# Two graph attention layers with products in three float32r parts: new orders on TensorE, ScalarE, VectorE and GpSimd, new PSUM banks, and no idle products

### What is the reference?

```python
# layer 0: 6 heads of 64, masked softmax attention
q, k, v = _heads(x @ Wq + bq), _heads(x @ Wk + bk), _heads(x @ Wv + bv)
scores = einsum('bhqd,bhkd->bhqk', q, k) / sqrt(64)
probs = softmax(scores + where(adj, 0.0, -9e15), axis=-1)
ctx = einsum('bhqk,bhkd->bhqd', probs, v)
x1 = layernorm(x + ctx @ Wf + bf)

# layer 1: 12 heads of 32, additive attention and a gate
h = einsum('bnd,ade->bane', x1, W)
th = tanh(h)
attn = (th @ w_src) + swapaxes(th @ w_dst, 2, 3)
attn = where(attn >= 0, attn, 0.2 * attn)
attn = softmax(where(~adj, -999.0, attn), axis=-1)
feat_out = elu(einsum('banm,bame->bane', attn, h) + b)
gate = sigmoid(x1 @ H_w.T + H_b)
out = layernorm(x1 + gate * feat_out + (1.0 - gate) * x1)
```

### What was edited?

All 20 idle products are gone, with the function that made them (those of the warm-up at the start stay). The lists of calls of TensorE, ScalarE, VectorE and GpSimd are permuted, the PSUM banks are assigned anew, and the pairs behind the TensorE calls follow the new banks. In the list of stores the first half of chunk 3 comes ahead of chunk 2. No operation is added or resized. GpSimd's marks stand first in its list, as before. The middle of the lists of ScalarE and of VectorE is left out below.

```diff
@@ -48,20 +48,20 @@
     BANK = {
         "first_q": ((0, 1, 2),),
         "first_k": ((3, 4, 5),),
-        "qk": ((), (6, 3, 4), (4, 2, 7), (7, 1, 5)),
-        "v": ((7, 2), (5, 0), (4, 7), (3, 6)),
-        "s0": ((0, 1), (6, 7), (6, 2), (1, 3)),
-        "s0_flip": ((1, 3), (0, 5), (1, 7), (3, 7)),
-        "context0": ((5, 6), (6, 2), (2, 1), (1, 4)),
-        "wf": ((1, 3), (6, 5), (6, 2), (7, 6)),
-        "x1_flip": ((3, 0), (5, 4), (5, 2), (6, 1)),
-        "h": ((2, 0), (5, 3), (3, 5), (3, 7)),
-        "h_flip": ((1, 6), (0, 2), (4, 7), (6, 1)),
-        "terms": ((6,), (6,), (4,), (4,)),
-        "logits": ((1, 4, 7, 3), (4, 5, 2, 4), (3, 7, 6, 1), (0, 4, 6, 1)),
-        "a1_flip": ((1, 7, 6, 1), (5, 2, 0, 4), (7, 5, 3, 6), (5, 3, 2, 0)),
-        "gate": ((0, 2), (0, 3), (2, 0), (4, 6)),
-        "pv1": ((0, 2), (7, 5), (1, 7), (4, 5)),
+        "qk": ((), (6, 7, 2), (3, 1, 7), (6, 4, 0)),
+        "v": ((4, 5), (3, 5), (1, 7), (0, 2)),
+        "s0": ((0, 1), (6, 0), (1, 2), (6, 4)),
+        "s0_flip": ((2, 4), (1, 7), (1, 7), (1, 5)),
+        "context0": ((0, 5), (2, 3), (7, 4), (5, 3)),
+        "wf": ((7, 0), (5, 2), (0, 1), (1, 2)),
+        "x1_flip": ((3, 0), (6, 1), (6, 0), (1, 6)),
+        "h": ((3, 6), (3, 6), (6, 0), (2, 4)),
+        "h_flip": ((5, 2), (7, 6), (5, 3), (7, 1)),
+        "terms": ((5,), (2,), (0,), (7,)),
+        "logits": ((3, 2, 4, 7), (5, 3, 4, 7), (6, 5, 3, 4), (6, 5, 3, 4)),
+        "a1_flip": ((1, 2, 4, 7), (0, 1, 6, 5), (2, 0, 7, 6), (3, 4, 6, 1)),
+        "gate": ((4, 7), (3, 7), (1, 5), (7, 5)),
+        "pv1": ((5, 3), (4, 0), (2, 0), (2, 7)),
     }
 
     ctx = ExitStack()
@@ -321,8 +321,8 @@
             exchange_in(3)
             store(0)
             store(1)
+            store_group(3, 0)
             store(2)
-            store_group(3, 0)
             store_group(3, 1)
 
             for c in range(CHUNKS):
@@ -426,25 +426,25 @@
             mark_rows(0)
             mark_rows(1)
             x_low(2)
+            x_low(3)
             sub0(0)
-            x_low(3)
+            biased_x(0)
+            low_half("wf")
             probs0(0)
             sub0(1)
-            low_half("wf")
-            biased_x(0)
-            probs0(1)
             biased_x(1)
             biased_x(2)
+            low_half("w1")
+            ones_beside_heads()
+            biased_x(3)
+            probs0(1)
+            low_half("hw")
             y_inverse_std(0)
             sub0(2)
-            low_half("w1")
-            ones_beside_heads()
+            probs0(2)
+            y_inverse_std(1)
             sub0(3)
-            y_inverse_std(1)
-            probs0(2)
             probs0(3)
-            biased_x(3)
-            low_half("hw")
             y_inverse_std(2)
             sub1(0, 0)
             sub1(0, 1)
@@ -592,142 +592,142 @@
             high_tile("wk", 2)
             high_half("wv")
             x_high(1)
+            x_high(2)
             q_out(0, 0)
-            x_high(2)
             q_out(0, 1)
+            q_out(0, 2)
             k_out(0, 0)
             k_out(0, 1)
-            q_out(0, 2)
+            q_out(1, 0)
             k_out(0, 2)
-            q_out(1, 0)
             k_out(1, 0)
             x_high(3)
             q_out(1, 1)
             high_half("wf")
+            k_out(1, 1)
+            q_out(1, 2)
+            k_out(1, 2)
             exp0(0)
-            high_half("w1")
-            q_out(1, 2)
-            k_out(1, 1)
-            k_out(1, 2)
-            probs0_out(0, 0)
-            exp0(1)
-            bias_high()
-            probs0_out(0, 1)
-            ctx_high(0, 0)
-            ctx_high(0, 1)
             q_out(2, 0)
-            k_out(2, 0)
             q_out(2, 1)
             q_out(2, 2)
+            k_out(2, 0)
             k_out(2, 1)
+            probs0_out(0, 0)
+            probs0_out(0, 1)
+            high_half("w1")
...
+            below_zero(1, 0)
+            gate_out(1, 1)
+            below_zero(1, 1)
+            exp_below(1, 0)
+            exp_below(1, 1)
             exp1(2, 0)
             leaky(3, 0)
             leaky(3, 1)
-            gate_out(1, 1)
-            below_zero(1, 0)
-            exp_below(1, 0)
+            exp1(2, 1)
+            probs1_out(2, 0, 0)
+            probs1_out(2, 0, 1)
+            probs1_out(2, 1, 0)
             leaky(3, 2)
             leaky(3, 3)
-            below_zero(1, 1)
-            exp_below(1, 1)
-            probs1_out(2, 0, 0)
-            exp1(2, 1)
-            probs1_out(2, 0, 1)
-            probs1_out(2, 1, 0)
             probs1_out(2, 1, 1)
             gate_out(2, 0)
             gate_out(2, 1)
             exp1(3, 0)
+            below_zero(2, 0)
+            exp1(3, 1)
             gate_out(3, 0)
+            exp_below(2, 0)
             probs1_out(3, 0, 0)
             probs1_out(3, 0, 1)
-            exp1(3, 1)
-            below_zero(2, 0)
-            below_zero(2, 1)
             probs1_out(3, 1, 0)
             probs1_out(3, 1, 1)
-            exp_below(2, 0)
+            below_zero(2, 1)
             exp_below(2, 1)
             gate_out(3, 1)
             below_zero(3, 0)
@@ -921,182 +921,182 @@
             low_tile("wq", 2)
             low_tile("wk", 2)
             first_x_low(2)
-            term_weights()
             x_low(1)
+            edge_bias(0)
             low_half("wv")
-            edge_bias(0)
-            v_out(0, 0)
+            edge_bias(1)
             scores_out(0, 0)
             scores_out(0, 1)
             max0(0)
+            term_weights()
             sum0(0)
             recip0(0)
-            edge_bias(1)
-            edge_bias(2)
-            v_out(0, 1)
-            v_out(1, 0)
+            v_out(0, 0)
+            missing_edges(0)
+            missing_edges(1)
             scores_out(1, 0)
-            missing_edges(0)
             scores_out(1, 1)
             max0(1)
-            sum0(1)
-            recip0(1)
-            v_out(1, 1)
-            missing_edges(1)
+            v_out(0, 1)
             ctx_low(0, 0)
             ctx_low(0, 1)
+            edge_bias(2)
+            sum0(1)
+            scores_out(2, 0)
             residual(0, 0)
+            recip0(1)
             residual(0, 1)
+            scores_out(2, 1)
+            v_out(1, 0)
             y_stats(0, 0)
             y_stats(0, 1)
+            v_out(1, 1)
             y_moments(0)
-            normalised(0, 0)
-            scores_out(2, 0)
-            scores_out(2, 1)
             max0(2)
             missing_edges(2)
-            missing_edges(3)
-            bias_halves()
-            normalised(0, 1)
-            x1_low(0, 0)
-            sum0(2)
+            normalised(0, 0)
...
             kept_x1(0, 1)
             elu(0, 0)
+            elu(0, 1)
             gated(0, 0)
-            h_out(3, 0)
-            h_out(3, 1)
-            elu(0, 1)
             gated(0, 1)
             plus_x1(0, 0)
             plus_x1(0, 1)
             z_stats(0, 0)
+            z_stats(0, 1)
+            mask1(2, 0)
+            z_moments(0)
             terms_low(3)
-            z_stats(0, 1)
+            max1(2, 0)
+            mask1(2, 1)
+            result(0, 0)
+            max1(2, 1)
+            denominators(1, 0)
+            h_out(3, 0)
+            average(1, 0)
+            denominators(1, 1)
+            average(1, 1)
+            result(0, 1)
             kept_x1(1, 0)
-            z_moments(0)
-            mask1(2, 0)
-            max1(2, 0)
-            result(0, 0)
-            result(0, 1)
-            denominators(1, 0)
-            denominators(1, 1)
-            average(1, 0)
-            average(1, 1)
-            mask1(2, 1)
-            max1(2, 1)
-            mask1(3, 0)
-            max1(3, 0)
             kept_x1(1, 1)
-            mask1(3, 1)
             elu(1, 0)
             elu(1, 1)
-            max1(3, 1)
             gated(1, 0)
             gated(1, 1)
             plus_x1(1, 0)
+            mask1(3, 0)
             plus_x1(1, 1)
+            max1(3, 0)
+            mask1(3, 1)
+            max1(3, 1)
+            z_stats(1, 0)
             denominators(2, 0)
             denominators(2, 1)
-            z_stats(1, 0)
+            average(2, 0)
             z_stats(1, 1)
+            h_out(3, 1)
             z_moments(1)
-            average(2, 0)
+            kept_x1(2, 0)
             average(2, 1)
-            kept_x1(2, 0)
+            elu(2, 0)
             result(1, 0)
             result(1, 1)
             kept_x1(2, 1)
             kept_x1(3, 0)
-            elu(2, 0)
+            gated(2, 0)
             elu(2, 1)
-            gated(2, 0)
+            kept_x1(3, 1)
             gated(2, 1)
             denominators(3, 0)
             denominators(3, 1)
             average(3, 0)
             average(3, 1)
             z_stats(2, 0)
-            kept_x1(3, 1)
             elu(3, 0)
             z_stats(2, 1)
             gated(3, 0)
+            z_moments(2)
             elu(3, 1)
```

(368 more changed lines are left out.)

17 lines of the change are left out of this document (11 added, 6 removed).

### Where does the old version spend its time?

The page is one execution under the profiler, slowest core; times in us unless marked ns, Lnnn a source line. Parts: engine busy times, 40 slices in busy tenths (PEclk is TensorE's granted clock), DMA queues, the critical chain, the costliest instruction groups (busy, mean ns, idle before and its releaser), DMA issues.

```text
span 143.5 us, 3776 instructions; the slowest of 8 cores (141.2 to 143.5 us)
## 1 busy us (share of the span) xinstructions
PE 122.5 (85%) x1504; PEld 115.4 (80%) x1504; DVE 102.9 (72%) x198; ACT 75.7 (53%) x160; POOL 61.5 (43%) x70
## 2 busy tenths in 40 slices
PE   5999979999999999998999999999799999940000
PEld 5999969999999989997799799998689999840000
DVE  0493533674336987759657998798799999994991
ACT  4546295614550555037433773997865698570500
POOL 8920055719992650269902044252006084105080
PEclk9999999999999999999999999999999999995555
DMA  4998999400000000000000000000001200020005
GB/s 136 278 278 238 334 329 323 189 9 0 5 0 5 2 5 0 5 0 0 10 22 0 5 14 14 5 0 12 20 4 28 112 2 5 0 107 7 0 0 219
DMA packets 4277, 9.75 MB, mean 68 GB/s; under 512 B 1106, under 2 KB 1940, under 8 KB 4260
## 3 DMA queue, kind: packets, MB, share of 16 engines
q1 hardware_dynamic: 4260, 9.51, 21.0%
HBM read 7.74 MB, written 1.77 MB: 66 GB/s over the span
## 4 chain that ended last, share of the span: by engine, by line
PE 53%; DVE 16%; DMA 12%; issue 7%; ACT 5%; SPq 3%; POOL 1%; POOLq 1%; DVEq 0%; ACTq 0%
PE bank L1112 13%; PE bank L1114 12%; PE bank L1113 12%; DMA x<-x_feat 8%; PE bank L1129 6%; DMA out<-z 3%; PE bank L1285 2%; DVE gate_bias L756 2%; PE bank L1191 2%; PE bank L1210 2%; DVE stats L898 2%; PE bank L1262 2%; PE bank L1247 2%; DVE no_edge L851 1%; DVE z L894 1%
## 5 line engine op out<-in xcount | busy, mean ns | idle before, releaser
L402 POOL TENSOR_TENSOR a<-a,max 128x768 f32<-128x768 f32 x8 | 12.4, 1556 | 17.8 <-DVE max L861 17.8
L374 POOL TENSOR_TENSOR s<-s,stat 128x768 f32<-128x768 f32 x4 | 5.9, 1474 | 17.0 <-DVE stat L807 17.0
L493 ACT ACTIVATE qT<-bank,cols 128x256 f32<-128x256 f32 x12 | 5.7, 475 | 10.8 <-PE bank L1114 10.4
L811 DVE TENSOR_REDUCE stat<-s 128x12 f32<-128x768 f32 x4 | 3.8, 953 | 7.6 <-ACT s L502 7.6
L558 ACT ACTIVATE a<-a 128x768 f32<-128x768 f32 x8 | 6.8, 847 | 4.0 <-POOL a L402 4.0
L856 DVE COPY_PREDICATED_SCALAR a<-no_edge,masked_val 128x768 f32 x8 | 8.7, 1089 | 0.0
L1112 PE MATMUL bank<-w_hi,xh 128*128 128x384 f32 x24 | 8.4, 350 | 0.0
L1112 PE MATMUL bank<-wv_hi,xh 128*128 128x384 f32 x24 | 8.4, 349 | 0.0
L1112 PE MATMUL bank<-wf_hi,ch 128*128 128x384 f32 x24 | 8.3, 344 | 0.0
L824 DVE TENSOR_TENSOR x<-bank,x_token 128x384 f32<-128x384 f32 x8 | 4.4, 555 | 5.3 <-PE bank L1114 5.2
L1112 PE MATMUL bank<-xh,wq_hi 128*128 128x256 f32 x27 | 8.2, 303 | 0.0
(11 more groups left out here) (148 smaller groups left out, 439.1 us busy)
## 6 DMA issues: line engine op xcount, KB each, us to landing
a<-first SPq DMA_DIRECT2D x3, 512.0 KB, 5.1
x_token<-x_tok SPq DMA_DIRECT2D x4, 384.0 KB, 16.5
x<-x_feat SPq DMA_DIRECT2D x3, 384.0 KB, 11.8
out<-z SPq DMA_DIRECT2D x3, 384.0 KB, 2.7
p1T<-wv SPq DMA_DIRECT2D x1, 576.0 KB, 8.7
h_and_values<-wf SPq DMA_DIRECT2D x1, 576.0 KB, 13.1
h_and_values<-w SPq DMA_DIRECT2D x1, 576.0 KB, 14.1
z<-hw_t SPq DMA_DIRECT2D x1, 576.0 KB, 17.1
```

The costliest lines, as they stand in the source:

```text
L374: pool.tensor_tensor(s0_blocks(c), s0_blocks(c), over_nodes(stat0[c % 2][:, 0, :], G * 2 * J0), ALU.subtract).then_inc(s_sub0, 1)
L402: pool.tensor_tensor(a1_blocks(c, part), a1_blocks(c, part), over_nodes(max1_blocks(c, part), OWN // 2), ALU.subtract).then_inc(s_sub1, 1)
L493: act.activation(qT[c % 2][:, m, :], q_first(m) if c == 0 else bank("qk", c, m)[:, 0:C], ACT.Identity, bias=bq_col[:, m:m + 1]).then_inc(s ...
```

### How fast was the old version?

| | |
|---|---|
| time, median of 3 runs | 143.88 us (143.44 to 144.24) |
| the profiled execution's own time | 145.27 us |
| its span on the slowest core, core 5 | 143.5 us (the others 141.2 to 141.8) |
| busy share: TensorE, weight loads, VectorE, ScalarE, GpSimd | 85%, 80%, 72%, 53%, 43% |
| mean granted TensorE clock, the 8 cores | 0.950 to 0.960 |
| TensorE waits before the scores of chunk 0 (line 1191, for ScalarE) | 1.0 us |
| TensorE waits before a flip of x1 (line 1129, for VectorE) | 0.2 us |
| TensorE waits before the averages (line 1285, for ScalarE) | 1.8 us |

### Faster or slower?

New time over old: 0.9686, so faster.

The kernel after takes 139.62 us (median of 4 runs, 139.14 to 139.69) against 144.06 us for the kernel before beside it. The ratio is 0.9686, 95% interval 0.964 to 0.9732: 4.5 us faster. The profiled execution took 139.66 us, with a span of 137.8 us on its slowest core.

What follows compares the result with a forecast made beforehand. The prediction took TensorE to bound the kernel until about 110 us, then VectorE. From 143.9 us it took 2.0 us passed on by VectorE and added 0.4 us for new waits: 142.3 us, range 139.9 to 145.0.

Steps and rivals of the forecast that it cites:

- 0.4 us of waits: Between the engines: new waits in the changed kernel take 0.4 us off the gain.
- The step that the idle products' time is won: TensorE, ahead of chunk 1's scores and x1's first flip: up to 4.2 us to win, 2.8 us left after new waits.
- The step that the last eight are worth nothing: TensorE's last part: removing eight idle products gains nothing, as TensorE waited 1.84 us even behind three of them.
- The step that VectorE must fill its idle time of 60 to 80 us, and passes on 2.0 us: VectorE takes the earlier products only if its order fills 5.4 us idle from 60 to 80; given 2.0 us.
- The step that the last average waits for the store of chunk 1: At the end: the last average still waits for that store, 5.0 us behind its result; the 16.5 us behind it stay.
- The strongest way to the other side: TensorE waits where idle products stood, clock falls to half, 2.7 us of products take 2.7 more: 145.0 us; slower 0.26.

### Why was the prediction right in direction and too small in size?

The prediction said 142.3 us, 139.9 to 145.0. The kernel took 139.62 us: faster, as forecast, but by 4.5 us (ratio 0.9686, 0.964 to 0.9732) and not by 1.6.

**The main cause, which the sum had no term for.** TensorE's new list computes the averages of chunk 1 and those of chunk 2 each ahead of a gate product of 1.8 us that the old list had ahead of them. VectorE, which in the last third works almost without gaps, reads the averages; ScalarE reads these gate products only behind work that the averages feed. From the start of the averages of chunk 0 to the end of the core's span the kernel before took 45.8 us and the kernel after 42.4 (medians of the eight cores), so 3.3 us were won there. With just the two gate products put back ahead of the averages, the five cores that kept their clock took 45.1 to 45.4 us: their place is worth about 2.7 of the 3.3 us. The averages of chunks 1 and 2 came 1.8 and 3.0 us later then, and VectorE waited 1.2 and 1.4 us for them. On the three other cores the clock fell to half behind waits of 1.65 and 1.82 us, they took 46.1 to 47.8 us, and the whole kernel took 144.54 us, as much as the kernel before. So of the 4.5 us some 2.7 hang on the place of the two products, some 0.7 on the last eight idle products, and the rest was won earlier, where the first twelve stood. The prediction summed the removed products, charged the new orders with 0.4 us of waits and gave them no gain. With all twenty idle products kept, the new orders and banks alone gave 1.4%, 2.1 us: 2.6 us behind the start of the averages of chunk 0, less a start 0.6 us later.

What this does not show is that the place of the two products is enough. The same two moves inside the old lists made the kernel 1.4% slower, since the logits that VectorE wanted next then came later. Which of the new moves in the lists of VectorE and ScalarE the gain needs, and whether the new banks matter, was not tried.

**The step that the idle products' time is won: nearly right in size, wrong in its reason.** It said that the first twelve, 1.27 and 1.72 us, and two waits near them give up to 4.2 us, of which 2.8 remain on TensorE. At the averages of chunk 0 TensorE's lead on core 5 was 1.8 us, or 2.4 for the same work, as a terms product of 0.6 us had moved ahead of them. The removal alone does not win this. Taken out of the old lists the twenty products gave nothing: 145.68 us, 1.4% slower than before. Waits of 1.1 to 2.2 and of 1.8 us took their places, and on one core the clock fell to half behind such a wait. The first five stood over a split of x that VectorE finished 0.05 us before they ended on core 5. The second flip of x1, which followed the next seven, waited for VectorE anyway, behind an operation that took 2.99 us beside one of GpSimd. In the new lists the seven stand where nothing else holds TensorE, and there they are worth their full length: put back alone into the kernel after, they cost 1.4 us by the medians and 1.8 by the ratios, for 1.72 us of products. So this gain belongs to the orders and the removal together.

**The step that the last eight are worth nothing.** Missed by little: with all twenty put back, the stretch from the averages of chunk 0 to the end took 43.2 us (median of the cores), against 42.5 with only the seven products ahead of the first flip of x1 put back, so the eight cost some 0.7 us.

**The step that VectorE must fill its idle time of 60 to 80 us, and passes on 2.0 us.** This is the term that was mis-sized. VectorE idles there as before (14.4 us busy, 14.6 before), and its gain lies at 80 to 120 us, with 38.9 us busy against 36.6. In place of the 2.0 us the end came 4.5 us earlier: VectorE had not only the removed products to follow but the averages, which on core 5 came 4.3 to 4.9 us earlier from chunk 1 on.

**The step that the last average waits for the store of chunk 1.** A misreading of one core. The prediction had the last average wait for that store, as core 5 does, for 2.0 us; on the seven others it did not wait, and after the change it does not on any core. It did no harm to the sum, as the prediction held constant what follows the result of chunk 1: on core 1 the time from the end of that result to the end of the span is 14.7 us before and after.

**The strongest way to the other side** was waits where the idle products stood, with a clock at half behind them. That mechanism is real: it showed on one core when the idle products alone were taken out of the old lists, and on three when the two gate products went back ahead of the averages. In the kernel after it did not occur: behind its waits of 1.0 to 2.3 us in the first 22 us, the longest wait of TensorE is 0.6 us, and the granted clock is 1.00 on all eight cores to 100 us. The Trainium skill (TensorE: Matmul & The Clock Gate, section "What's actually happening") says that the gate lets through either all or half of the pulses. Behind waits the traces agree: stretches of 1 us read 1.00 or 0.50, and between these only where the clock changes. They do not agree everywhere: in the old lists without idle products the four cores of one die together read 0.81 for some 4 us, with TensorE busy throughout.

### What carries over to other kernels?

When several chunks are in flight and another engine is the dense one, ask of each product of the leading engine who reads it and when: work that is read late goes behind work that the dense engine waits for. Try such a move together with the lists of the readers, as the same two moves were worth 3.4% in lists made for them (2.7 us by order alone, the rest lost clock) and cost 1.4% in others. Filler products are free only where the engine would wait; before removing them, look for what ends just behind them, and after it for waits and for the granted clock on every core, not on the slowest alone. When cores start unevenly, cut their spans at one event that all of them have and compare the stretch behind it: here that told 0.7 us apart where the whole spans overlapped.

### What was not expected of the hardware?

- Waits of TensorE of the same length had different ends on different cores of one execution. Behind 1.8 us of waiting in the old lists without idle products, the clock stayed at 1.00 behind this wait on seven cores, and on core 2 it fell to 0.50 for about 3 us, in which a 128x256 product took 0.41 us instead of 0.28. With the two gate products put back, it fell on three of eight cores. The slowest core counts, so one such fall sets the time of the whole kernel.
- In the kernel after, core 1 waited 2.3 us at 19 us and kept its clock. With all twenty idle products in the new lists, core 7 waited 2.4 us before the same scores and ran at 0.50 from about 22 to 25 us: the first five idle products, from 14.1 to 15.3 us, did not prevent it.
- In one execution of eight the four cores of one die read 0.81 together for some 4 us, from about 27 to 32 us, with TensorE busy throughout, while the other die read 1.00. What sets it off is not shown.
- A VectorE operation took up to six times as long beside one of GpSimd (all on core 5). The gate bias (2 x 384 elements) took 2.99 us beside GpSimd's split of `w` (2.69 us) and 0.60 us when moved behind it; the normalisation (128 x 384) took 0.46 us behind the split and 2.79 us in its place. In the kernel after, the first normalisation took 1.62 us beside a GpSimd operation of 1.48 us, and the gate bias 1.83 us beside one of 1.58 us. Each ended 0.2 to 0.4 us behind GpSimd's operation. No run moved the operation of GpSimd.
